# The feed-forward phase of a transformer layer: token tiles of 512 instead of 256, with the second matmul in two passes

## What was changed

The tile becomes 512 tokens, four in a sequence. PSUM has room for the second matmul of 256 tokens only, so it is done twice per tile: for the tokens 256 to 511 in a pass of its own, right behind the maximum, with the quantizing of all 512 tokens; for the tokens 0 to 255 between the stages of the next tile. Each pass reads all w2 chunks. There is one buffer for the tile's input where there were two. The sum takes the result of the second matmul straight from PSUM, so it stands where its bank is complete: two blocks behind each pass.

```diff
-        self.TT = min(256, L)
+        self.TT = min(512, L)
...
-        xqsw = [Buf(mix.ap[:, i * KC * TT:(i + 1) * KC * TT], "xqsw%d" % i)
-                for i in (0, 1)]
+        xqsw = [Buf(mix.ap[:, 0:KC * TT], "xqsw")]
...
+        def mm2_ops(t, hc, tbs, wb):
+            for tb in tbs:
+                for half in range(2):
+                    ps_o = self.pb[2 + 2 * (tb % 2) + half]
+                    self.op("pe", ... nc.tensor.matmul(ps_o.ap, ...,
+                                start=(hc == 0), stop=(hc == NHC - 1)), ...)
+        def mk_m_conv(t, hc):
+            wb = w2tb[hc % 2]
             def d():
+                mm2_ops(t, hc, range(NTB // 2), wb)
                 if hc + 2 < NHC:
                     self.dma(wb, self.w2t_sp[hc + 2, :, :],
                              q="sp" if hc % 2 == 0 else "act")
...
             # mk_asm: dma x into xtile; for each half
-                                ostage.ap[...], ostage.ap[...],
-                                oevac[2 * k + half].ap, ALU.add)
+                            nc.vector.scalar_tensor_tensor(
+                                ostage.ap[...], ps_o.ap, sc2.ap[:, k:k + 1],
+                                ostage.ap[...], ALU.mult, ALU.add)
...
             for hc in range(NHC):
                 if hc + 1 < NHC:
                     stage_a(hc + 1)
-                while qq and nq[0] < min(hc + 3, NHC):
-                    qq.pop(0)()
-                    nq[0] += 1
                 if mq:
                     mq.pop(0)()
                 stage_b(hc)
-                if asmq and hc % 16 == 9:
-                    asmq.pop(0)()
...
+            if t > 0:
+                for k in range(NTB // 2):
+                    mk_asm(t - 1, k)()
             # (maximum over the tile, scales)
             self.dma(w2tb[0], self.w2t_sp[0, :, :], q="sp")
             self.dma(w2tb[1], self.w2t_sp[1, :, :], q="act")
+            for i in range(NHC + 2):
+                if i < NHC:
+                    mk_q(t, i)()
+                if i >= 2:
+                    hc = i - 2
+                    wb = w2tb[hc % 2]
+                    mm2_ops(t, hc, range(NTB // 2, NTB), wb)
+                    if hc + 2 < NHC:
+                        self.dma(wb, self.w2t_sp[hc + 2, :, :],
+                                 q="sp" if hc % 2 == 0 else "act")
+            for k in range(NTB // 2, NTB):
+                mk_asm(t, k)()
+            self.dma(w2tb[0], self.w2t_sp[0, :, :], q="sp")
+            self.dma(w2tb[1], self.w2t_sp[1, :, :], q="act")
             for hc in range(NHC):
-                qq.append(mk_q(t, hc))
-                mq.append(mk_m(t, hc))
+                mq.append(mk_m_conv(t, hc))
         while mq:
             mq.pop(0)()
+        for k in range(NTB // 2):
+            mk_asm(NT - 1, k)()
```

More of the change, by code:

```diff
@@ L1231, in phase_P4 @@
         mix = self.mix
-        mixf = mix.ap.bitcast(F32)
         scr = self.scr
@@ L1235, in phase_P4 @@
         nseam = NT - 1
-        xqsw = [Buf(mix.ap[:, i * KC * TT:(i + 1) * KC * TT], "xqsw%d" % i)
-                for i in (0, 1)]
-        amixw = [Buf(mix.ap[:, 4096 + i * NTB * D:4096 + (i + 1) * NTB * D],
-                     "amixw%d" % i) for i in (0, 1, 2)]
+        xqsw = [Buf(mix.ap[:, 0:KC * TT], "xqsw")]
+        amixw = [Buf(mix.ap[:, 4096:8192], "amixw0"),
+                 Buf(mix.ap[:, 12288:16384], "amixw1")]
+        ostage = Buf(mix.ap[:, 8192:10240].bitcast(F32), "ostage")
         w2tb = [Buf(mix.ap[:, 10240 + 1024 * i:11264 + 1024 * i],
                     "w2tb%d" % i) for i in (0, 1)]
-        oevac = [Buf(mixf[:, 6144 + j * 512:6656 + j * 512], "oevac%d" % j)
-                 for j in range(2 * NTB)]
+        xtile = Buf(self.sml2.ap[:, 960:1984], "xtile")
         hbuf = [Buf(scr.ap[:, i * (TT + 2):(i + 1) * (TT + 2)], "h%d" % i)
@@ L1254, in phase_P4 @@
         absb2 = [Buf(self.sml.ap[:, 504:504 + TT], "absb0"), tq]
[L1255 to L1260, removed]
+        tqI = [Buf(tq.ap.bitcast(I16)[:, i * TT:(i + 1) * TT], "tqI%d" % i)
+               for i in (0, 1)]
         seam_all = Buf(self.sml2.ap[:, 256:256 + max(1, NHC * 2 * (NT - 1))],
@@ L1308, in mk_q @@
             par = hc % 2
-            qa, qb = qscA[par], qscB[par]
-            ui_ap = qb.ap.bitcast(I16)
+            qa = accA[par]
+            qib = tqI[par]
+            qi = qib.ap
             def d():
@@ L1317, in d @@
                 self.op("dve", lambda: nc.vector.tensor_scalar(
-                    ui_ap[:, 0:TT], qa.ap, C_RND, C_RND,
-                    ALU.add, ALU.subtract), reads=[qa], writes=[qb])
+                    qi, qa.ap, C_RND, C_RND,
+                    ALU.add, ALU.subtract), reads=[qa], writes=[qib])
                 self.op("act", lambda: nc.scalar.copy(
-                    h2q[:, hc * 1024:hc * 1024 + TT], ui_ap[:, 0:TT]),
-                    reads=[qb], writes=[h2slot[hc]])
-            return d
-        def mk_m(t, hc):
+                    h2q[:, hc * 1024:hc * 1024 + TT], qi),
+                    reads=[qib], writes=[h2slot[hc]])
+            return d
+        def mm2_ops(t, hc, tbs, wb):
+            for tb in tbs:
+                for half in range(2):
+                    ps_o = self.pb[2 + 2 * (tb % 2) + half]
+                    self.op("pe", lambda tb=tb, half=half, ps_o=ps_o,
+                            wb=wb: nc.tensor.matmul(
+                                ps_o.ap,
+                                h2q[:, hc * 1024 + tb * 128:
+                                    hc * 1024 + tb * 128 + 128],
+                                wb.ap[:, half * 512:half * 512 + 512],
+                                start=(hc == 0), stop=(hc == NHC - 1)),
+                            reads=[h2slot[hc], wb], writes=[ps_o])
+        def mk_m_conv(t, hc):
             wb = w2tb[hc % 2]
             def d():
[L1329 to L1339, removed]
+                mm2_ops(t, hc, range(NTB // 2), wb)
                 if hc + 2 < NHC:
@@ L1342, in d @@
                              q="sp" if hc % 2 == 0 else "act")
[L1343 to L1353, removed]
             return d
         def mk_asm(t, k):
-            am_b = amixw[t % 3]
+            am_b = amixw[t % 2]
             def a():
@@ L1362, in a @@
                 for half in range(2):
+                    ps_o = self.pb[2 + 2 * (k % 2) + half]
                     self.op("dve", lambda half=half:
@@ L1370, in a @@
                             reads=[am_b, xtile], writes=[ostage])
-                    self.op("dve", lambda half=half:
-                            nc.vector.tensor_tensor(
+                    self.op("dve", lambda half=half, ps_o=ps_o, k=k:
+                            nc.vector.scalar_tensor_tensor(
                                 ostage.ap[:, half * 512:half * 512 + 512],
+                                ps_o.ap, sc2.ap[:, k:k + 1],
                                 ostage.ap[:, half * 512:half * 512 + 512],
-                                oevac[2 * k + half].ap, ALU.add),
-                            reads=[ostage, oevac[2 * k + half]],
-                            writes=[ostage])
+                                ALU.mult, ALU.add),
+                            reads=[ps_o, sc2, ostage], writes=[ostage])
                 self.dma(self.out_d[s, tok0:tok0 + 128, :], ostage.ap,
@@ L1380, in mk_asm @@
             return a
-        qq = []
         mq = []
-        asmq = []
         for t in range(NT):
             t0 = t * TT
[L1387 to L1399, removed]
+            xq_b = xqsw[0]
+            am_b = amixw[t % 2]
+            self.dma(Buf(xq_b.ap.rearrange("p (kc c) -> p kc c", kc=KC),
+                         "xqbv"),
+                     self.xqs_sp[s][:, :, t0:t0 + TT].rearrange(
+                         "kc p c -> p kc c"), writes=(xq_b,))
             self.dma(am_b.ap[:, 0:NTB * D].rearrange("p (tb d) -> p tb d",
@@ L1500, in phase_P4 @@
             stage_a(0)
-            nq = [0]
             for hc in range(NHC):
@@ L1558, in phase_P4 @@
             self.dma(w2tb[1], self.w2t_sp[1, :, :], q="act")
-            for hc in range(NHC):
-                qq.append(mk_q(t, hc))
-                mq.append(mk_m(t, hc))
[L1562 to L1569, removed]
+            for i in range(NHC + 2):
[12 more added lines that the diff above has]
+            self.dma(w2tb[1], self.w2t_sp[1, :, :], q="act")
+            for hc in range(NHC):
+                mq.append(mk_m_conv(t, hc))
         while mq:
             mq.pop(0)()
-        while asmq:
-            asmq.pop(0)()
+        for k in range(NTB // 2):
+            mk_asm(NT - 1, k)()
 def _host_prep(inputs):
```

## The computation

```python
xn = _layernorm(x)
x = x + attn(xn, Wk, Wq, Wv, Wo, bo) + ffn(xn, w1, conv_w, conv_b, w2)

def _L0_ffn_ref(x, w1, conv_w, conv_b, w2):       # 1024 -> 4096 -> 1024
    h = bit_linear(x, w1)
    h = depthwise_conv1d(h.transpose(0, 2, 1), conv_w, conv_b)   # 3 taps
    h = silu(h.transpose(0, 2, 1))
    return bit_linear(h, w2)

def act_quant(x):                                  # inside bit_linear, per token
    scale = 127.0 / clip(max(abs(x), axis=-1), 1e-05)
    return clip(round(x * scale), -128, 127) / scale
# the weights are rounded to -1, 0, 1 times their mean size
```

## Baseline

| what | value |
|---|---|
| time, median of 2 runs | 4670.77 us (4666.57 to 4674.97) |
| profiled execution | 4670.46 us, span of its slowest core 4668.9 us |
| busy: PE / DVE / ACT | 49% / 48% / 32% of the span |
| mean granted TensorE clock of the slowest core | 0.761 |
| longest share of the chain that ended last | DMA mix<-w2t_sp, 10% |
| first and last matmul of L1413 in the second sequence | 3742.42 and 4554.5 us |
| granted clock in 3820-3880 / 4420-4480 / 4600-4668 us | 0.95 / 0.80 / 0.70 |

### Its profile

One profiled execution on the slowest core, in us unless ns is written; L12 is line 12 of the kernel. 1 busy time (PEld: TensorE's weight loads), 2 busy tenths in 40 slices (PEclk: granted clock), 3 DMA queues, 4 the chain that ended last, 5 costly groups with the idle time before them and its releaser, 6 DMA issues.

```text
span 4668.9 us, 58561 instructions; the slowest of 8 cores (4632.9 to 4668.9 us)
## 1 busy us (share of the span) xinstructions
PE 2299.7 (49%) x14132; PEld 1441.8 (31%) x14132; DVE 2257.1 (48%) x5447; ACT 1490.7 (32%) x3005; POOL 12.8 (0%) x132
## 2 busy tenths in 40 slices
PE   0000213776722656666665114776623566666664
PEld 0000112444611234333332012445612234333331
DVE  2223554223234157777774333223333277777773
ACT  2331311110012046555552342110022055555551
POOL 0000000000000000000000000000000000000000
PEclk9999986886555868888887556876555778888886
DMA  4335584110010313333333211110000313333333
GB/s 106 94 99 149 163 270 116 35 35 10 1 39 1 113 24 98 111 111 104 107 102 109 70 48 51 33 34 4 9 30 16 109 33 102 107 109 110 110 100 113
DMA packets 265468, 371.61 MB, mean 80 GB/s; under 512 B 122132, under 2 KB 146870, under 8 KB 262840
## 3 DMA queue, kind: packets, MB, share of 16 engines
q1 hardware_dynamic: 107448, 229.43, 15.6%
q10 hardware_dynamic: 157696, 138.44, 11.0%
HBM read 309.06 MB, written 58.74 MB: 79 GB/s over the span
## 4 chain that ended last, share of the span: by engine, by line
PE 32%; DMA 24%; DVE 22%; issue 11%; ACT 8%; DVEq 1%; ACTq 1%; SPq 1%; POOL 0%; POOLq 0%
DMA mix<-w2t_sp 10%; PE pb L1333 7%; PE pb L740 5%; PE pb L976 5%; PE pb L1413 5%; DMA h<-w 3%; PE pb L769 2%; DMA scr<-x 2%; PE pb L1196 2%; DMA wkqv_sp<-h 2%; DVE scr L1421 2%; DVE scr L1469 2%; DMA h<-wo_sp 1%; DMA h<-q_sp 1%; PE pb L447 1%
## 5 line engine op out<-in xcount | busy, mean ns | idle before, releaser
L1333 PE MATMUL pb<-mix,h 128*128 128x512 bf16 x2048 | 616.0, 430 | 483.5 <-DMA mix<-w2t_sp 390.2
L1413 PE MATMUL pb<-mix,w1t 128*128 128x256 bf16 x4096 | 625.5, 305 | 59.8 <-DVE scr L1421 59.3
L1413 PEld LDWEIGHTS pb<-mix,w1t 128*128 128x128 bf16 x4096 | 439.2, 109 | 284.6 <-issue 131.1
L1456 ACT ACTIVATE scr<-scr,sml 128x256 f32<-128x256 f32 x512 | 304.8, 595 | 506.6 <-DVE scr L1450 312.7
L1333 PEld LDWEIGHTS pb<-mix,h 128*128 128x128 bf16 x2048 | 213.0, 105 | 745.4 <-issue 653.4
L740 PE MATMUL pb<-mix,h 128*128 128x512 bf16 x1024 | 266.7, 429 | 140.6 <-DMA h<-wkqv_sp 117.1
L1480 ACT ACTIVATE h<-scr 128x256 f32<-128x256 f32 x512 | 213.4, 417 | 333.9 <-DVE scr L1475 193.9
L1475 DVE SCALAR_TENSOR_TENSOR scr<-scr,sml 128x256 f32<-128x256 f32 x512 | 247.9, 484 | 56.6 <-DVE scr L1469 4.1
L1421 DVE TENSOR_TENSOR scr<-pb,invbc 128x256 f32<-128x256 f32 x512 | 215.2, 420 | 120.5 <-PE pb L1413 117.4
L605 PE MATMUL pb<-idf_sb,sml 128*1 128x128 f32 x32 | 11.9, 372 | 522.3 <-ACT scr L598 266.3
L1320 ACT CAST h<-sml 128x256 bf16<-128x256 int16 x512 | 204.6, 404 | 176.1 <-PE pb L1333 97.0
(11 more groups left out here) (204 smaller groups left out, 3066.0 us busy)
## 6 DMA issues: line engine op xcount, KB each, us to landing
mix<-w2t_sp SPq DMA_DIRECT2D x256, 256.0 KB
mix<-w2t_sp ACTq DMA_DIRECT2D x256, 256.0 KB
h<-w SPq DMA_DIRECT2D x64, 512.0 KB
h<-w SPq DMA_DIRECT2D x16, 2048.0 KB
scr<-x SPq DMA_DIRECT2D x48, 512.0 KB
h<-wo_sp ACTq DMA_DIRECT2D x64, 256.0 KB
out<-scr SPq DMA_DIRECT2D x32, 512.0 KB
invbc<-x SPq DMA_DIRECT2D x16, 512.0 KB
```

Source lines behind the costliest of these rows:

```text
L1333: wb=wb: nc.tensor.matmul(ps_o.ap, h2q[:, hc * 1024 + tb * 128: hc * 1024 + tb * 128 + 128], wb.ap[:, half * 512:half * 512 + 512], start= ...
L1413: nc.tensor.matmul(psm.ap[:, 0:TT], self.w1t.ap[:, kc * DH + hc * 128: kc * DH + hc * 128 + 128], xq_b.ap[:, kc * TT:(kc + 1) * TT], start ...
L1456: nc.scalar.activation(acc1.ap[:, 0:TT], hcur.ap[:, 1:TT + 1], AF.Identity, bias=self.cb.ap[:, hc:hc + 1], scale=self.cw2.ap[:, 3 * hc + 1 ...
```

## Timing with the edit

Change in run time: +1.1%.

The changed kernel took 4706.97 us (median of 11 runs, 4700.46 to 4752.17), the kernel before 4656.12 us (median of 10). The ratio is 1.0106, with a 95% interval from 1.0078 to 1.0134: about 51 us slower. The profiled execution took 4732.03 us, the span of its slowest core 4730.5 us; in it cores 0 to 3 were granted a lower clock than cores 4 to 7 (0.736 to 0.746 against 0.746 to 0.752), so the phases are compared by medians over all cores.

A forecast was written before the change was run, and what follows sets the result against it. Lone passes go at the flush's pace, with w2 loads ending most waits; VectorE paces conv stages. 363 + 397 + 10 + 100 + 36 + 40 - 12 = 934 us against 926: 16 in two sequences, plus 20 unpriced; predicted 4700 us, range 4570 to 4810.

The forecast's parts named there:

- what had not been priced: Start-up of the passes, left out of the summed terms: 20 us added for it.
- the seams' loads: Loads of columns at tile borders: 3 scattered ones needed instead of 7, saving about 12 us per sequence.
- 363 us for five passes: Four quantizing passes and the flush, uncovered by other work: 5 x 32 chunks at 2.27 us per sequence.
- Conv stages: Conv stages without quantizing: VectorE about 3.1 us a chunk, 4 x 32 chunks, 397 us per sequence.
- 10 for the low clock: Conv stages: about 10 us per sequence added for stretches at the lower clock.
- 16 to fill the pipeline: Start of a tile after its input lands: 4 us each to fill the pipeline, counted with the input's 40 us.
- The sums and the next tile's input: Between passes, nothing hiding it: sums some 11 us, nine times, 100; next tile's 1 MB input 40 in all.
- The maximum's chain: The chain of each tile's maximum: about 9 us, four times, 36 us per sequence.
- the comparison: Feed-forward phase per sequence, changed kernel against kernel before: 934 against 926 us, 8 us more, 16 in two.
- The way to a faster kernel: Lone passes at 2.0 us a chunk, sums overlapping the next stage: 45 + 40 us less per sequence, about 4540 us.

## Review

### Why the prediction was right, term by term

The forecast was 4700 us, and 4707 was measured. That they lie within 7 us is in part luck. The forecast built on a kernel before of 4671 us, and ten runs put that at 4656, 15 lower; its difference of 29 us was 22 smaller than the measured 51 (0.78% to 1.34%). Its own sum, 16 us for the terms and 20 for what had not been priced, gives 4707 where it wrote 4700. It priced one feed-forward phase, from the first conv matmul to the end of the span, at 934 us with 12 taken off for the seams' loads, which lie ahead of it, so 946 on the path. The slowest core of the changed kernel took 948.4 us (3782.06 to 4730.5), the median of the eight 952.3. The terms below are those of the slowest core.

- **Main cause.** In the kernel before, the second matmul and its w2 loads (2.6 us each, two buffers) lie between the conv work of the next tile, for seven tiles of eight. The change lets five of eight passes per sequence stand alone, and there the round trip of a w2 buffer (load, short wait, four matmuls, only then the next load) sets the pace: about 4.4 us per round, 2.2 us per chunk, 71 to 74 us per pass. With four buffers in these passes and the same loads the kernel took 4360.3 us, 0.9368 of the kernel before instead of 1.0106; with the loads left out it took 4339.3 us. So nearly all that the exposed loads cost, over 7% of the time, was waiting for a buffer, not for bytes. With deeper buffering the wide tile beats the old kernel with its two buffers; whether it would beat the old kernel with four was not run. The forecast took 2.27 us a chunk from the last pass of the kernel before, which stood alone already, and so 363 us for five passes; measured were 71.4 + 73.6 + 72.5 + 73.8 + 71.5 = 362.8 us.
- **The lone passes alone** would have been a heavy loss: with every pass alone but tiles of 256 the kernel took 5309 us, 670 more than the kernel before. The wide tile, with five passes instead of eight, gives some 620 of that back. The small result is the difference of two large terms.
- **Conv stages** (first matmul, taps and SiLU of a tile, with the other pass between them) were put at 397 us, plus 10 for the low clock and 16 to fill the pipeline, 423. Measured: 110.1 + 102.2 + 103.1 + 109.9 = 425.3. A chunk costs 3.02 us where 3.07 was forecast. VectorE on the changed kernel, one tap to the next chunk's:
```profile
4075.49 0.75 DVE L1448 SCALAR_TENSOR_TENSOR scr<-scr,sml 128x512 f32<-128x512 f32 x1
...
4078.51 0.75 DVE L1448 SCALAR_TENSOR_TENSOR scr<-scr,sml 128x512 f32<-128x512 f32 x1
```
- **The sums and the next tile's input**: behind each pass two blocks of 128 tokens get x and the attention's result added and are stored, and here errors met that cancel. The forecast counted nine such pairs of blocks in a sequence at 11 us, but there are eight. It took 3.84 us for the x load everywhere, while in the three gaps between a lone pass and the next tile, where it shares the queues with the attention tile and a w2 load, it takes 7.4 to 8.2 us, so a pair costs 12.8 on average. And it took 8 us for the 1 MB input of a tile, for which it had no row; that takes 6.2 to 6.4. Sums and inputs together were forecast at 124 us, without the filling of the pipeline, and measured at 121.5 (31 behind conv stages, 62.9 + 14 behind lone passes, 13.6 at the end). With two x and two output buffers in the sums the kernel took 4617.4 us, 73 less by the ratios.
- **The maximum's chain** (from the last tap to the scales of a tile): forecast 36 us for four, measured 10.3 + 9.5 + 9.5 + 9.6 = 38.9.
- **The seams' loads**, three scattered ones in place of seven, were sized too large. Saving 12 us was forecast; seven loads take 18.5 us on the chain of the kernel before and three take 13.7 on that of the changed one, so some 5.
- **The step that was weakest** is the comparison. The forecast put the phase from the first conv matmul on at 20 us more (946 against 926). The 926 us of the kernel before were read on its slowest core, and the median of its cores is 919.8; against the 952.3 of the changed kernel that is 32.5 us more. The 20 us added for what had not been priced covered most of the rest. A bare sum would have given 4687.
- **The way to a faster kernel** that the forecast named, chunks at 2.0 us in the lone passes and sums that overlap with the next stage, did not come about by itself. Both halves exist, as the runs show: more matmuls in the passes, which hold the clock up, took 1.0% off, and the doubled buffers of the sums 1.6%.

The Trainium skill, page "SBUF — State Buffer", section "The DMA setup-cost knee", says that a DMA costs about 2 us whatever its size, and the rest by bytes at 436 GB/s. By that formula a chunk of 256 KB is estimated at 2.6 us; the trace agrees, with 2.49 to 2.67 us in a lone pass. That a part of this kind can be hidden behind other loads is what the run with four buffers shows, with 195 to 208 GB/s in the passes.

### What to carry to other kernels

Before work is taken out from beside other work, price its loads as a loop of their own: (landing + wait + use) / buffers. If that is longer than the engines' time for a chunk, the pass wants more buffers, and it is worth a look whether the buffers of the stage that has just ended are free for them, as the tile's input was here. The landing must be priced as it is with that many loads in flight: it rose from 2.6 us to between 3.6 and 5.3. And when a large restructuring is forecast to change little, look at its two big terms one by one: here the costly one, 363 us a sequence, fell to about 205 with four buffers. Before that gain is put down to the restructuring, the same mend belongs in the kernel before.

### What the runs showed of the hardware

The granted clock took part in a DMA wait. While TensorE waits for loads about a third of the time (busy 45.8 of 70 us and 48.4 of 72 us), the clock lies between its two levels (0.74 and 0.67 in these stretches), four matmuls take up to 1.88 us at 1.2 GHz instead of 1.04 at 2.4, and since the buffer is released only behind them, the next load starts later. 1280 added matmuls, which nobody reads, made the kernel some 45 us faster (clock 0.95 in the passes). The Trainium skill, page "TensorE: Matmul & The Clock Gate", section "HAM oscillation — how this bites in real kernels", describes a matmul kernel whose clock swings because it waits for DMA; the rows here agree.

Loads also set one another's landing. A 512 KB x load takes 4.0 to 4.1 us behind a conv stage and 7.4 to 8.2 us beside a 1 MB and a 256 KB load; two of them issued before the end of a pass lengthen its last w2 loads from 2.6 to between 4.2 and 6.7 us.
